# Layer-0 routed experts in 47 blocks of 128 tokens instead of 31 groups of 256, with weight loads that a table can skip

### What does this kernel compute?

```python
def _experts_all(x, g, gb, w1, b1, w2, b2):
    y = jax.nn.gelu(jnp.einsum('bsd,edf->bsef', x, g) + gb, approximate=False)
    y = y * (jnp.einsum('bsd,edf->bsef', x, w1) + b1)
    return jnp.einsum('bsef,efd->bsed', y, w2) + b2

aff = jax.nn.sigmoid(jnp.einsum('bsd,de->bse', x, wa))
topk_p, topk_i = jax.lax.top_k(aff, 2)
topk_p = topk_p / jnp.sum(topk_p, axis=-1, keepdims=True)
combine = jnp.sum(jax.nn.one_hot(topk_i, 16) * topk_p[..., None], axis=2)
routed = jnp.einsum('bsed,bse->bsd', _experts_all(x, rg, rgb, rw1, rb1, rw2, rb2), combine)
shared = jnp.sum(_experts_all(x, sg, sgb, sw1, sb1, sw2, sb2), axis=2)
return x + shared + routed
```

### Which lines change?

Groups have 128 rows, so 47 blocks instead of 31 groups are enough. They are taken as four strands of 12 consecutive blocks each (the last of 11): step g works on block 12 x (g mod 4) + g // 4. Weights now lie in memory as one row of 8 KB (gate and up) and one of 4 KB (down) per partition, and are loaded by indirect DMAs from GpSimd; where a block has the expert of the block before it in its strand, its indices (`load_of`) are out of bounds, nothing is moved, and the strand's raw weights stay. The split into hi and lo is still made for each block, into two sets of buffers. The tokens are stationary in the gate and up product too (512 columns, gate and up side by side), so the hidden block is turned by two more transposes. The biases are added by one more matmul, whose stationary operand selects the expert. The SyncE queue now stores the results.

```diff
...
-GRP = 256
+GRP = P
 NG0 = (2 * T) // GRP + E0 - 1
+NGA = NG0 + 1
+U0 = 4
+NH0 = NGA // U0
...
+    k.token_of = rt("token_of", [P, NGA], I32)
+    k.load_of = rt("load_of", [P, NGA], I32)
+    k.expert_here = rt("expert_here", [P, NGA], F32R)
...
                 def group_tables():
-                    step(vec.tensor_tensor(gsel[:, :, :], iota_g[:, :].unsqueeze(2).to_broadcast([P, NG0, E0]),
+                    step(vec.tensor_tensor(gsel[:, :, :], iota_g[:, 0:NG0].unsqueeze(2).to_broadcast([P, NG0, E0]),
                                            ends[:, :].unsqueeze(1).to_broadcast([P, NG0, E0]), ALU.is_ge))
                     sync()
                     step(vec.tensor_reduce(gef[:, :], gsel[:, :, :], AX.X, ALU.add))
                     sync()
                     step(vec.tensor_scalar(gef[:, :], gef[:, :], float(E0 - 1), None, ALU.min))
-                    sync()
-                    step(vec.tensor_copy(k.group_expert[:, :], gef[:, :]))
-                    step(vec.tensor_tensor(gsel[:, :, :], iota_e[:, :].unsqueeze(1).to_broadcast([P, NG0, E0]),
-                                           gef[:, :].unsqueeze(2).to_broadcast([P, NG0, E0]), ALU.is_equal))
-                    vec.wait_ge(s_b, 64)
-                    for a, table in enumerate((rgb, rub)):
-                        for f in range(FB):
-                            sync()
-                            step(vec.tensor_tensor(gprod[:, :, :], gsel[:, :, :], table[:, f, :].unsqueeze(1).to_broadcast([P, NG0, E0]),
-                                                   ALU.mult))
-                            sync()
-                            step(vec.tensor_reduce(k.group_bias[:, :, 2 * a + f], gprod[:, :, :], AX.X, ALU.add))
+                    step(vec.tensor_scalar(part_e[:, :], part[:, :], 32.0, -32.0, ALU.is_ge, ALU.mult))
+                    sync()
+                    step(vec.tensor_tensor(part_e[:, :], part[:, :], part_e[:, :], ALU.add))
+                    step(vec.tensor_scalar(load_f[:, :], gef[:, :], float(P), part[:, 0:1], ALU.mult, ALU.add))
+                    step(vec.tensor_tensor(same[:, 1:NG0], gef[:, 1:NG0], gef[:, 0:NG0 - 1], ALU.is_equal))
+                    sync()
+                    step(vec.tensor_scalar(k.expert_here[:, 0:NG0], gef[:, :], part_e[:, 0:1], None, ALU.is_equal))
+                    step(vec.memset(same[:, :].rearrange("p (a b) -> p a b", b=NH0)[:, :, 0:1], 0.0))
+                    sync()
+                    step(vec.scalar_tensor_tensor(k.load_of[:, 0:NG0], same[:, 0:NG0], float(E0 * P), load_f[:, :], ALU.mult, ALU.add))
...
+        two = lambda name, shape, dt=F32: [k.sb(f"e0_{name}{p}", shape, dt, ctx) for p in range(2)] * 2
+        four = lambda name, shape, dt=F32: [k.sb(f"e0_{name}{p}", shape, dt, ctx) for p in range(U)]
+        w1_raw, w2_raw = four("w1_raw", [P, KD * 2 * F0]), four("w2_raw", [P, FB * D])
+        w1_hi, w1_lo = two("w1_hi", [P, KD * 2 * F0], F32R), two("w1_lo", [P, KD * 2 * F0], F32R)
+        w2_hi, w2_lo = two("w2_hi", [P, FB * D], F32R), two("w2_lo", [P, FB * D], F32R)
+        b1_raw, b1_hi = k.sb("e0_b1_raw", [P, 2 * F0], F32, ctx), k.sb("e0_b1_hi", [P, 2 * F0], F32R, ctx)
+        b1 = k.sb("e0_b1", [P, 2 * F0], F32R, ctx)
+        xg = four("xg", [P, D])
+        xt_hi, xt_lo = two("xt_hi", [P, KD * P], F32R), two("xt_lo", [P, KD * P], F32R)
+        ge, hf = two("ge", [P, F0]), two("hf", [P, F0])
+        ht_hi, ht_lo = two("ht_hi", [P, FB * P], F32R), two("ht_lo", [P, FB * P], F32R)
+        y = four("y", [P, D])
...
+        past = lambda h, p, n: not (isinstance(h, int) and U * h + p < n)
+        y_rows = k.y0.rearrange("(g p) d -> g p d", p=P)
 
         with nc.Block() as block:
             @block.sync
             def _(sp):
-                def load(h, p):
-                    g = 2 * h + p
-                    e = sp.value_load(k.group_expert[0:1, bass.ds(g, 1)], min_val=0, max_val=E0 - 1)
-                    if started(h):
-                        sp.wait_ge(s_wlo, g - 1)
-                    for a, name in enumerate(("rg", "rw1")):
-                        sp.dma_start(raw[p][:, a * W:(a + 1) * W].rearrange("p (b n) -> p b n", b=KD),
-                                     io[name][bass.ds(e, 1)].rearrange("e (b p) n -> p (e b) n", p=P)).then_inc(s_w[p], 16)
-                    if started(h):
-                        sp.wait_ge(s_vlo, g - 1)
-                    sp.dma_start(raw[p][:, 2 * W:].rearrange("p (f n) -> p f n", f=FB),
-                                 io["rw2"][bass.ds(e, 1)].rearrange("e (f p) n -> p (e f) n", p=P)).then_inc(s_v[p], 16)
-
-                three_stages(sp, NG0, load, nothing, nothing)
+                for r in (0, 32):
+                    sp.dma_start(b1_raw[r:r + E0, :], io["b1"]).then_inc(s_b1, 16)
+
+                def store(h, p):
+                    sp.wait_ge(s_ysb, U * h + p + 1)
+                    sp.dma_start(y_rows[bass.ds(NH0 * p + h, 1)].rearrange("g p d -> p (g d)"), y[p][:, :]).then_inc(s_y[p], 16)
+
+                three_stages(sp, NG0, nothing, nothing, store, unroll=U)
+                for p in range(U):
+                    sp.wait_ge(s_y[p], 16 * ((NG0 + U - 1 - p) // U))
...
             @block.gpsimd
             def _(pool):
...
+                def rows(h, p):
+                    if h:
+                        pool.wait_ge(s_g[p], 16 * h)
+                        pool.wait_ge(s_tps, U * (h - 1) + p + 1)
+                    c = NH0 * p + h
+                    pool.indirect_dma_start(xg[p][:, :], None, k.rows, bass.IndirectOffsetOnAxis(k.token_of[:, c:c + 1], 0)
+                                            ).then_inc(s_g[p], 16)
+
+                def gate_up(h, p):
+                    if h:
+                        pool.wait_ge(s_w[p], 16 * h)
+                        pool.wait_ge(s_wlo, U * (h - 1) + p + 1)
+                    c = NH0 * p + h
+                    pool.indirect_dma_start(w1_raw[p][:, :], None, io["w_gate_up0"], bass.IndirectOffsetOnAxis(k.load_of[:, c:c + 1], 0),
+                                            bounds_check=E0 * P - 1, oob_is_err=False).then_inc(s_w[p], 16)
+
+                def down(h, p):
+                    if h:
+                        pool.wait_ge(s_v[p], 16 * h)
+                        pool.wait_ge(s_vlo, U * (h - 1) + p + 1)
+                    c = NH0 * p + h
+                    pool.indirect_dma_start(w2_raw[p][:, :], None, io["w_down0"], bass.IndirectOffsetOnAxis(k.load_of[:, c:c + 1], 0),
+                                            bounds_check=E0 * P - 1, oob_is_err=False).then_inc(s_v[p], 16)
+
+                gate_up(0, 0)
+                rows(0, 0)
+                pool.memset(b1[:, :].bitcast(F32), 0.0).then_inc(s_zero, 1)
+                down(0, 0)
+                for p in range(1, U):
+                    gate_up(0, p)
+                    rows(0, p)
+                    down(0, p)
+                for g in range(U, NG0):
+                    rows(g // U, g % U)
+                    gate_up(g // U, g % U)
+                    down(g // U, g % U)
 
             @block.tensor
             def _(pe):
                 def turn(h, p):
...
+                    pe.wait_ge(s_g[p], 16 * (h + 1))
+                    if past(h, p, 2):
+                        pe.wait_ge(s_tlo, U * h + p - 1)
                     for b in range(KD):
...
+                        mm = pe.transpose(bank[p % 2][:, b * P:(b + 1) * P], xg[p][:, b * P:(b + 1) * P], k.ident[:, :])
                     mm.then_inc(s_tps, 1)
 
                 def gate_up(h, p):
...
+                    g = U * h + p
+                    if not past(h, p, 1):
+                        pe.wait_ge(s_b1lo, 1)
                     pe.wait_ge(s_wlo, g + 1)
                     pe.wait_ge(s_tlo, g + 1)
...
+                    if past(h, p, 2):
                         pe.wait_ge(s_h, g - 1)
...
+                    out = bank[2 + p % 2][:, :]
+                    for b in range(KD):
+                        t, c = slice(b * P, (b + 1) * P), slice(b * 2 * F0, (b + 1) * 2 * F0)
+                        mm3(pe, out, xt_hi[p][:, t], xt_lo[p][:, t], w1_hi[p][:, c], w1_lo[p][:, c], b == 0, False)
+                    pe.matmul(out, k.expert_here[:, NH0 * p + h:NH0 * p + h + 1].to_broadcast([P, P]), b1[:, :], start=False, stop=True).then_inc(s_gu, 1)
+
+                def turn_hidden(h, p):
+                    pe.wait_ge(s_h, U * h + p + 1)
+                    if past(h, p, 2):
+                        pe.wait_ge(s_hlo, U * h + p - 1)
+                    for f in range(FB):
+                        mm = pe.transpose(bank[4 + p % 2][:, f * P:(f + 1) * P], hf[p][:, f * P:(f + 1) * P], k.ident[:, :])
+                    mm.then_inc(s_ht, 1)
 
                 def down(h, p):
...
+                    g = U * h + p
                     pe.wait_ge(s_hlo, g + 1)
                     pe.wait_ge(s_vlo, g + 1)
...
+                    if past(h, p, 2):
+                        pe.wait_ge(s_ysb, g - 1)
```

(144 more changed lines are left out.)

72 lines of the change are left out of this document (10 added, 62 removed).

### What does the profiler show before the change?

How to read it: one execution, slowest core, us unless ns; L and a number is a source line. 1 busy time by engine, 2 the same in 40 slices (tenths; PEclk the granted TensorE clock), 3 DMA queues, 4 the chain that set the end, 5 groups by cost and what they waited for, 6 DMA issues and landing times. The chain is left out here.

```text
span 1643.2 us, 23435 instructions
## 1 busy us (share of the span) xinstructions
PE 1401.9 (85%) x8186; PEld 1196.2 (73%) x8186; DVE 1062.4 (65%) x1837; ACT 698.8 (43%) x1123; POOL 612.8 (37%) x607
## 2 busy tenths in 40 slices
PE   6999769999699999963899879998598899999960
PEld 5787657776599999952799868887466777777750
DVE  4688746234467767645787456775474688888857
ACT  4121032000366565631455444442332288888850
POOL 1455500000322222214465423333036377777734
PEclk8999979999799999995999979997699799999995
DMA  4000040000688888843210000000321899999958
GB/s 161 1 1 26 27 131 0 1 1 0 208 272 292 273 280 283 277 145 115 65 52 14 1 33 2 27 27 27 110 100 51 318 343 341 347 345 345 347 131 306
DMA packets 112519, 239.25 MB, mean 146 GB/s; under 512 B 13481, under 2 KB 48297, under 8 KB 112443
## 3 DMA queue, kind: packets, MB, share of 16 engines
q1 hardware_dynamic: 84699, 169.55, 29.5%
q0 software_dynamic: 18784, 51.39, 11.3%
q10 hardware_dynamic: 8960, 17.30, 2.7%
HBM read 187.49 MB, written 50.72 MB: 145 GB/s over the span
## 5 line engine op out<-in xcount | busy, mean ns | idle before, releaser
L1049 POOL COPY e_index<-r_token_of 128x2 int32 (+1 forms) x31 | 7.9, 255 | 368.9 <-POOLq L602 202.5
L66 PE MATMUL bank<-e_xt_hi,e_w_hi 128*128 128x256 f32 x496 | 142.8, 288 | 0.0
L68 PE MATMUL bank<-e_xt_hi,e_w_lo 128*128 128x256 f32 x496 | 140.2, 283 | 0.0
L67 PE MATMUL bank<-e_xt_lo,e_w_hi 128*128 128x256 f32 x496 | 140.1, 282 | 0.0
L2421 POOL DMA_INDIRECT sums<-e_y,r_target_of x64 | 110.2, 1721 | 68.2 <-DMA sums<-e_y,r_target_of 41.1
L1150 DVE TENSOR_TENSOR e_w_lo<-e_raw,e_w_hi 128x2048 fp32r<-128x2048 f32 x31 | 71.1, 2292 | 84.9 <-ACT e_w_hi L1107 84.9
L2531 DVE TENSOR_TENSOR e_w_lo<-r_w_early,e_w_hi 128x1536 fp32r<-128x1536 f32 x48 | 84.6, 1763 | 24.3 <-ACT e_w_hi L2495 22.6
L66 PEld LDWEIGHTS bank<-e_xt_hi,e_w_hi 128*128 128x128 f32 x496 | 94.1, 190 | 0.0
L67 PEld LDWEIGHTS bank<-e_xt_lo,e_w_hi 128*128 128x128 f32 x496 | 94.1, 190 | 0.0
L68 PEld LDWEIGHTS bank<-e_xt_hi,e_w_lo 128*128 128x128 f32 x496 | 94.0, 189 | 0.0
L66 PE MATMUL bank<-e_w_hi,e_xt_hi 128*96 128x384 f32 x256 | 90.3, 353 | 3.4 <-DVE e_w_lo L2531 3.4
(11 more groups left out here) (464 smaller groups left out, 4720.8 us busy)
## 6 DMA issues: line engine op xcount, KB each, us to landing
r_w_early<-in_w_gate_up SPq DMA_DIRECT2D x48, 768.0 KB
e_raw<-in_rw SPq DMA_DIRECT2D x62, 512.0 KB
r_w_early<-in_w_down SPq DMA_DIRECT2D x24, 768.0 KB
e_raw<-in_rg SPq DMA_DIRECT2D x31, 512.0 KB
results<-e_y ACTq DMA_DIRECT2D x31, 512.0 KB, 5.3
rows<-resid SPq DMA_DIRECT2D x8, 1024.0 KB, 4.3
r_w_first<-in_w_gate_up SPq DMA_DIRECT2D x8, 768.0 KB
e_w_raw<-in_w_down SPq DMA_DIRECT2D x8, 768.0 KB
```

Source lines behind the costliest of these rows:

```text
L66: pe.matmul(out, a_hi, b_hi, start=start, stop=False)
L67: pe.matmul(out, a_hi, b_lo, start=False, stop=False)
L68: return pe.matmul(out, a_lo, b_hi, start=False, stop=stop)
```

### How long did it take before?

| what | before |
|---|---|
| time of the profiled execution | 1644.98 us |
| span of its profile | 1643.2 us |
| TensorE busy over the span | 1401.9 us (85%) |
| VectorE, ScalarE, GpSimd busy over the span | 1062.4, 698.8, 612.8 us |
| mean granted TensorE clock over the span | 0.919 |
| 480 to 720 us: TensorE, VectorE, ScalarE, GpSimd busy | 240.00, 167.48, 146.51, 49.10 us |
| 480 to 720 us: granted clock, DMA share, rate | 1.00, 0.80, 267 GB/s |
| 720 to 740 us, behind the stage: TensorE busy | 5.23 of 20.00 us |
| longest wait for weights of the stage, at its start (ScalarE) | 26.1 us |

### What was predicted before the run?

A chain over ScalarE, VectorE and TensorE was to bound layer 0's routed experts: 47 blocks of 5.8 us, 273 instead of 291, gain 18 us; group tables 2 us more. Forecast 1625 us, between 1603 and 1645.

### What happened to the run time?

Change in run time: -2.4%.

The changed kernel takes 1606.26 us (median of 4 runs, 1603.08 to 1606.87) against 1644.91 us in the same comparison; the ratio is 0.9759, 95% interval 0.9742 to 0.9776. The profiled execution took 1606.87 us, its span is 1605.1 us.

The account below looks back on a forecast made before the run.

Parts of the forecast that it names:

- a chain over ScalarE, VectorE and TensorE: Routed experts of layer 0: weight rounding, subtraction, product, turn and rounding of the turned block close each period, about 5.8 us.
- the sum of that chain: Per block of layer 0's routed experts: 5.56 us plus five handovers at 0.05, about 5.8; 273 us for 47.
- TensorE's own time: Routed experts of layer 0: a block streams 10,496 columns, 5.07 us at the old rate; 47 blocks would take 238 us.
- the skipped loads: Weight loads of layer 0's routed experts: skipping them gains nothing by itself, since TensorE did not wait for loads.
- The way to the slow side: GpSimd's indirect loads: issuing grows with the row, block 6.7 us, stage 315, kernel about 1667; chance of slower 0.10.
- The group tables: Ahead of the stage: four products and four reductions go, first two operations grow; 2 us counted on the path.

### Why was the prediction right, and where it was mis-sized?

**The main cause.** The change is faster because TensorE has less to stream for the same tokens, in a form in which the smaller blocks stay cheap. TensorE bound the stage before (busy 240.00 of 240 us in its steady part) and nearly binds it after (175.05 of 180). 31 groups of 256 streamed 19,456 columns each, 603,000 in all; 47 blocks of 128 stream 10,496 each, 493,000 in all, 18% less, because the blocks have room for 6,016 rows, of which 4,096 are used, instead of 7,936, while a row costs a little more (82 columns instead of 76, for the bias and the two turns). The stage, from the first gate-and-up matmul to the last down matmul, fell from 290.9 to 256.7 us, and the kernel from 1644.91 to 1606.26 us.

**In this kernel small blocks pay only with the tokens stationary.** With the blocks, strands and loads of the change but the weights as the stationary operand of the gate and up products, and thus 48 matmuls of 128 columns where the change has 12 of 512, the kernel took 1741.93 us, 136 us more than with the change and 98 more than the kernel before took beside it (1643.69). The traces show a 128-column matmul every 0.11 us, a 256-column one (in the kernel before) every 0.12 and a 512-column one every 0.23: from 256 down to 128 columns almost nothing is saved. In the first case TensorE's weight loads were busy 173.26 of 180 us, which fits a short matmul that waits for its stationary operand; since each matmul has one such load, no run tells this from a fixed cost of each matmul.
**That a chain over ScalarE, VectorE and TensorE closes the period, the time from one block to the next, was right.** The prediction had found it from the program order: round the gate-and-up weights, subtract, multiply the hidden block, turn it, round it, and then the next weights. Leaving out the bias matmul, which took 0.26 us of TensorE's work from a block and nothing from the chain, left the weight passes 5.39 us apart in the steady part, as they were, and TensorE's idle time ahead of the turn grew from 5.0 to 13.7 us in a stretch of 180; the kernel took 1603.08 us. Shortening ScalarE's weight pass by 0.2 us, on the engine that is the least busy of the three, brought the period from 5.39 to 5.28 us and the kernel to 1599.04 us. GpSimd, which in the steady stretch was idle only about 0.3 us between one issue and the next, is ruled out by the same run: its work was not touched, and the period fell.

**What the prediction did not see is a second path of the same length.** It closes over two blocks and runs through all of TensorE's matmuls from the turn of one hidden block to the last down matmul, then through four passes of ScalarE and two of VectorE. In the changed kernel it takes 10.76 us, two periods of 5.38. With ScalarE's weight pass shortened the short chain alone would have come to some 5.17 us; the long one took 10.51 us for two blocks, 5.26 each, and the period stayed there. TensorE was then busy 178.13 of 180 us. In the changed kernel it was idle 4.95 us of 180, 0.15 us a block or some 7 us of the stage: by busy times, that is all that the waits cost.

**The step that was mis-sized is the sum of that chain.** It was put at 5.8 us a block, 273 us for 47; it measures 5.37 from start to start, 47 x 5.38 = 253 us, and 257 with the ends, for which the prediction counted nothing. The prediction added 0.05 us at each of five handovers, a figure that no row supports, and took 0.47 us for rounding the turned block, the length of a gelu of the same size. In the trace the handover from ScalarE to VectorE costs 0.03 us and the one from VectorE to TensorE 0.06, but where the next instruction is on the same engine it starts before the end of the last: the product begins 0.08 us before the subtraction's end is due, and the next weight pass 0.10 us before the rounding's. That rounding takes 0.385 us itself and so adds only 0.28. At 47 blocks the 0.43 us make 20 us. The measured time lies 19 us under the forecast of 1625, and the gain of 39 us is nearly twice the 20 that were forecast. 16 of the 19 us lie in the stage (257 us against 273); the rest is a balance of two things, told below: the stage began 0.8 us later and not 2 earlier, and some 4.6 us came in stretches behind it. So the fit of the 19 to the 20 is partly luck.

**TensorE's own time was put about right:** 5.07 us a block by columns. Its busy time is 5.23, with modelled ends; with ScalarE's pass shortened, two turns of hidden blocks once began 5.16 us apart (597.81 and 602.97 us), so it can do a block in that. With the chain at 5.37, there is little more to gain from shortening it.

**That the skipped loads give nothing by themselves was right, but only just.** With every block loading its weights the kernel took 1605.37 us against 1606.26, with a period of 5.39 us in both. The 44 MB that the skip saves are not waited for. Yet without it the DMA engines are full (share 1.01 at 387 GB/s, where the change has 0.65 at 212), and 2.1 MB a block at that rate take 5.4 us, the very period. By this estimate a shorter period would need the skip; no run tried one without it. The Trainium skill, page "DMA: Bandwidth & Descriptors", section "Where 436 GB/s comes from", names about 358 GB/s as what binds transfers between HBM and SBUF; the 387 sustained here over 180 us lie above it, and under the 435 that it gives for the ports; here the measured rate decides.

**The way to the slow side did not come.** It was that issuing an indirect load grows with the row, to 3.8 and 1.9 us for rows of 8 and 4 KB. They took 1.15 and 1.25 us in the mean of the steady stretch; of the first four blocks' loads all took 1.0 to 1.3 us but one of 2.0. With the skip taken away, so that all rows are moved, they took 1.15 and 1.29 us. So in these runs the issue followed neither the row's size nor whether anything was moved.

**The group tables gave about 0.5 us, where 2 were counted.** On VectorE four products and four reductions are gone from the path, but TensorE had waited for the operation behind them only 0.44 us. From the first operation of these tables to VectorE's last one of the stage ahead it took 17.0 us before and 16.4 us in four kernels that differ from the changed one by a single edit each, none of which touches these operations' sizes. From TensorE's first transpose of the stage ahead to the same end it was 204.1 us before and 201.9 to 202.1 us in the four: 2 us, most of them ahead of these tables, where other tables became smaller too; what gave them was not tried. In the profiled execution of the change itself it was 205.0 us, and the stage began 0.8 us later than before: there TensorE's granted clock was 0.85 and then 0.80 from 400 to 410 us, where the kernel before and the same code with every weight load made had 1.00.

**The rest of the gain is not an effect that any run shows.** 34.2 of the 38.1 us between the spans lie in the stage and 0.7 in the step from it to the next, against a start 0.8 us later. Another 3.9 us come up in the attention of layer 1, whose code is the same: from its first transpose of the tokens to that of the next stage it took 417.9 us before and 414.0 after, but 412.9 to 419.6 in those four kernels. That looks like a spread between executions rather than an effect of the change. The mean granted clock of this stretch goes the same way: 0.91 for the shortest, 0.90 for 414.0 us, 0.89 before and for the longest. That the clock makes the difference was not tried.

Whether the order in four strands with four sets of raw weights is worth anything without the skip was not tried either.

### What carries over to other kernels?

Where blocks are padded to a fixed size and TensorE is the bound, ask whether a smaller block keeps its matmuls wide: here it paid with 512 columns and lost with 128. Make the tokens, which are now only 128, the stationary operand, and pay for it with extra turns. When the per-block costs of three engines come close to each other (here 175, 157 and 148 us busy of 180), follow the program orders around one period, and around two, and add starts to starts, not durations plus handovers. A saved transfer is worth only what somebody waits for; test it by taking the saving away.

### What did the runs show of the hardware that was not expected?

- The DMA engines carried 387 GB/s over 180 us, weights and token rows to the core and results from it, while VectorE's and ScalarE's passes kept their lengths (weight pass 1910 ns against 1911 with 212 GB/s).
- An indirect load whose indices are all out of bounds still costs GpSimd its issue: 1.15 us in the mean for the 8 KB rows both with the skip, which by the 44 MB saved leaves out some 28 of 47 blocks' loads, and without it.
- The gather of 2 KB token rows, 0.96 us an issue at the start of the stage and in the kernel before, showed 2.06 us in the steady stretch, longer than the loads with wider rows beside it. With weights stationary, where a block took 8.08 us, it was back at 0.96 us and the gate-and-up load showed 2.41. With ScalarE's weight pass shortened, where the period fell by 0.12 us, the gather's mean fell to 1.94 us and the gate-and-up load stayed at 1.14. So such a span seems to contain a wait; for what, was not tested.
- A matmul of 128 columns began every 0.11 us and one of 256 every 0.12, each with a fresh stationary operand; one of 512 every 0.23.
